# Attention on one core: the two halves of each row maximum joined on GpSimd, the two transposes of a head pair placed behind different product groups, the store of finished pairs issued later

## The chip, the cores and the metric

The kernel runs on one core of a Trainium2 chip. The metric is the device time of one execution in microseconds, the median of several runs. The engines are named as the profile names them: PE (TensorE matmul; PEld is its weight load), DVE (VectorE), ACT (ScalarE), POOL (GpSimd) and SP (SyncE, which here only issues DMAs).

## What is computed

The reference is a layer norm, then attention and a feed-forward block with ternary weights side by side, and a residual sum. Only the attention is touched by the change:

```python
q = (x @ Wq.T).reshape(B, S, H, Hd)      # B, S, H, Hd = 8, 1024, 16, 16
k = (x @ Wk.T).reshape(B, S, H, Hd)
v = (x @ Wv.T).reshape(B, S, H, Hd)
energy = jnp.einsum('bqhd,bkhd->bhqk', q, k)
attn = jax.nn.softmax(energy / jnp.sqrt(jnp.float32(D)), axis=-1)
out = jnp.einsum('bhqk,bkhd->bqhd', attn, v).reshape(B, S, D)
...
x = x + _L0_attn_ref(xn, ...) + _L0_ffn_ref(xn, ...)
```

## The kernel before

The program has two parts. `part_a` makes the layer norm, the projections and the feed-forward block, writes Q, K and V for every head to HBM, and leaves the residual sum in `Y`. `part_b` is the attention. It takes the 128 heads two at a time: 64 **pairs**, written as 16 iterations (`NIT`) of four pairs (`UN`).

One pair is 8 steps (`STEPS`, counted by t). PE's program, written out by hand in `body` (L1099 on), takes two steps together; this text calls such a stretch a **group** and names it by its first step: group 0, 2, 4 and 6 of a pair. In each group PE issues, in a fixed order:

- eight score matmuls (`score_slot`, L1046), each 512 columns into one of three banks of `ps_scores`; ACT turns each into probabilities with one `Exp` (`exps`, L931);
- eight matmuls for the row maxima (`max_slot`, L176) of a later pair, each into one of four banks of `ps_maxima`; DVE takes the maximum of each over 512 keys (L983) into `max_halves`. These are the **slots** 0 to 31 of a pair. They run one to two pairs ahead: in group 0 and group 2 of pair j stand slots 16 to 31 of pair j+1, in groups 4 and 6 slots 0 to 15 of pair j+2 (`lead`, L836);
- three blocks of products with V (`products`, L1066), two steps behind (`LAG`): block 0 after the third maxima matmul, block 1 in the middle, block 2 at the end.

Each slot is the maximum over half the keys. DVE joins the halves of a pair (`join`, L990: 128x32 to `max_cols`, 128x16) at the start of group 4 (`TURN` is 4). PE transposes the result to rows (`turn_cols`, L1074), ACT copies them out of `ps_maxima` (`copy_rows`, L938), POOL splits them into a high and a low part (`rows`, L894 and L896), and SP writes these four times with small DMAs into the next pair's `q_stack` (`place_rows`, L163). The first score matmul of the next pair waits for these DMAs (`rows_placed`, in `score_slot`).

The finished output of pair j-1 goes the other way. ACT copies `ps_out` to `o_t` before the first `Exp` of step 2 (`copy_o`, L952); block 0 of group 2 waits for that (`o_copied`). In group 4 PE transposes `o_t` with four matmuls (`turn_o`, L1081), directly behind `turn_cols`; both stand in `turns` (L1085), behind block 0. ACT copies the result (`copy_turned`, L945), DVE takes the reciprocal of the sums (`reciprocal`, L997, in step 5), and POOL normalises (`norm_o`, L902), adds into `Y` (L914) and, after every fourth pair, stores (L918). In POOL's program `rows` of pair n+2 stand ahead of `norm_o` of pair n.

The two transposes borrow two banks of `ps_maxima`. `FIRST` = 3 and `max_bank` (L820) make both borrowed banks stand together behind slot 2: slots 3 and 4 wait until the slot two before them is taken (not four before), and slots 5 and 6 wait for `rows_copied` and `out_copied`. `turn_o` itself waits until slot 0 is taken.

```python
if n == FIRST + 2:
    waitp(pe, rows_copied, it, j - 2, 1, 1)
elif n == FIRST + 3:
    waitp(pe, out_copied, it, j - 2, 1, 0)
else:
    before = n - 2 if n in (FIRST, FIRST + 1) else n - 4
```

Of the kernel before, what the change touches and what calls it, by code (L numbers as in the profile page):

```python
# [54 lines left out]
FIRST = 3  # L55
# [710 lines left out]
def part_b(nc, qk_d, v_d, out, shared):  # L766
    with ExitStack() as ctx:
# [19 lines left out]
        turned = sb("turned", [P, 2 * NT, VC])  # L787
        on = sb("o_norm", [P, 2 * NT, HD])
# [15 lines left out]
        out_copied = sem("out_copied")  # L804
        o_normed = sem("o_normed")
# [14 lines left out]
        def max_bank(j, i):  # L820

            return (2 * (j - 1) + (i if i < FIRST else i + 2)) % 4

        def cols_bank(j):

            return (2 * (j + 1) + FIRST) % 4

        def out_bank(j):

            return (2 * (j + 1) + FIRST + 1) % 4  # L830

# [54 lines left out]
        def _(pool):  # L886
            for r in range(EARLY_PAIRS, UN):
                nc.gpsimd.memset(ks[r][:].bitcast(F32), 1.0).then_inc(stacks_set, 1)

            def rows(n):  # L890

                pool.wait_ge(rows_copied, n)
                wait(pool, rows_placed[(n - 1) % 2], 0, 0, 64 * ((n - 1) // 2 + 1))
                nc.gpsimd.tensor_copy(mhi[:], mneg[:]).then_inc(row_hi_ready, 1)  # L894
                pool.wait_ge(row_hi_ready, n + 1)
                nc.gpsimd.tensor_tensor(mlo[:], mneg[:], mhi[:].bitcast(F32), ALU.subtract).then_inc(row_lo_ready, 1)  # L896
# [7 lines left out]

            rows(1)
            for n in range(PAIRS):
                b, g, j = n // (2 * UN), n // UN % 2, n % UN
                if n + 2 < PAIRS:
                    rows(n + 2)
                norm_o(n)  # L910

                pool.wait_ge(o_normed, n + 1)
                yv = Y[:, 2 * b + g, :, j * 2 * HD:(j + 1) * 2 * HD].rearrange("p (q t) c -> p t q c", q=2)
                nc.gpsimd.tensor_tensor(yv, yv, on[:].rearrange("p (t q a) c -> p t q (a c)", q=2, a=2),  # L914
                                        ALU.add).then_inc(y_added, 1)
                if j == UN - 1:
                    pool.wait_ge(y_added, n + 1)
                    pool.dma_start(out[b, :, g * P:(g + 1) * P].rearrange("(t p) c -> p t c", p=P),  # L918
                                   Y[:, 2 * b + g]).then_inc(y_stored, 16)
# [4 lines left out]
        def _(act):  # L924
# [29 lines left out]
            def body(it, first, last):  # L954
                for j in range(UN):
                    for t in range(STEPS):
                        if t == LAG and not (first and j == 0):

                            copy_o(it, j - 1)
                        if t != TURN:  # L960
                            exps(it, j, t, range(4))
                        else:
                            exps(it, j, t, range(3))
                            if not (last and j == UN - 1):
                                copy_rows(it, j + 1)
                            if not (first and j == 0):
                                copy_turned(it, j - 1)
                            exps(it, j, t, range(3, 4))

# [6 lines left out]
        def _(dve):  # L976

            def maxima(it, j, i):

                for n in (2 * i, 2 * i + 1):  # L980
# [4 lines left out]

            def join(it, j):

                waitp(dve, maxima_taken, it, j, SLOTS, -2 * AHEAD)
                waitp(dve, cols_turned, it, j, 1, 0)
                nc.vector.tensor_reduce(mcol[:].rearrange("p (a n) -> p a n", a=2), joined(mpart, j % 2), AX_X,  # L990
                                        ALU.max).then_inc(cols_ready, 1)
# [9 lines left out]
            def body(it, first, last):  # L1001
                for j in range(UN):
                    for t in range(STEPS):
                        ahead, g = lead(t)
                        maxing = not (last and j + ahead >= UN)
                        more = not (last and j == UN - 1)
                        if t == TURN and more:
                            join(it, j + 1)
# [6 lines left out]
                        if t == TURN + 1 and not (first and j == 0):  # L1015
                            reciprocal(it, j - 1)
# [5 lines left out]
        def _(pe):  # L1022
            def max_slot(it, j, n):
# [5 lines left out]
                if n == FIRST + 2:  # L1029
                    waitp(pe, rows_copied, it, j - 2, 1, 1)  # L1030
                elif n == FIRST + 3:
                    waitp(pe, out_copied, it, j - 2, 1, 0)
                else:
                    before = n - 2 if n in (FIRST, FIRST + 1) else n - 4
# [36 lines left out]
            def turn_cols(it, j):  # L1071

                waitp(pe, cols_ready, it, j, 1, 1)
# [3 lines left out]
            def turn_o(it, j):  # L1077

                waitp(pe, o_copied, it, j, 1, 1)
# [4 lines left out]

            def turns(it, j, first, last):  # L1085

                if not (last and j == UN - 1):
                    turn_cols(it, j + 1)
                if last and j + 2 >= UN:
                    waitp(pe, out_copied, it, j, 1, -1)  # L1090
                else:
                    waitp(pe, maxima_taken, it, j, SLOTS, SLOTS + FIRST - 2 - 2 * AHEAD)
                if not (first and j == 0):
                    turn_o(it, j - 1)
# [8 lines left out]
            def body(it, first, last):  # L1103
                for j in range(UN):
                    for t in range(0, STEPS, 2):
# [19 lines left out]
                        if t == TURN:  # L1125
                            turns(it, j, first, last)
# [5 lines left out]
                        product(1)  # L1132
                        score_slot(it, j, 4 * t + 6)
# [9 lines left out]
            pe.wait_ge(out_copied, PAIRS - 1)  # L1143
# [36 lines left out]
```

## Time and profile before

| what | before |
|---|---|
| median of 3 runs | 1726.96 us (1725.95 to 1727.94) |
| the profiled execution, its own time | 1723.96 us |
| its span | 1722.2 us |
| granted TensorE clock, mean | 0.993 |
| PE busy | 1685.7 us (98%) |
| DVE busy | 1517.6 us (88%) |
| ACT busy | 1377.9 us (80%) |
| POOL busy | 201.9 us (12%) |

The shares are means over two parts with different limits. `part_a` ends, and the pairs begin, at about 437 us; from there on DVE's slices all read nine tenths or more until the last pairs. Times in the trace are microseconds from the start of the span. A row of the order of time merges instructions of one kind that follow one another; "x8" behind it is their count, and its length runs from the start of the first to the end of the last. A busy PE is not PE at its peak, so where PE waits is read from its weight loads (PEld).

### The profile page before, as it was taken

How to read it: one execution, taken by the hardware profiler on the slowest of the kernel's cores; microseconds unless marked ns; L12 is line 12 of the kernel's file. 1: busy time of each engine (PE TensorE's matmuls, PEld its weight loads, DVE VectorE, ACT ScalarE, POOL GpSimd, SP SyncE). 2: the span in 40 equal slices, each digit the busy share in tenths (PEclk: the TensorE clock that was granted, in tenths of full speed). 3: DMA queues.
4: the chain of work that ended last, by engine and by line, in shares of the span. 5: the costliest groups of instructions: out<-in, count | busy, mean ns of one | idle time of the engine just before them, and what ended most of it. 6: DMA issues, size and time to landing. Idle time of an engine off the chain costs nothing.

```text
span 1722.2 us, 42709 instructions
## 1 busy us (share of the span) xinstructions
PE 1685.7 (98%) x15044; PEld 922.2 (54%) x15044; DVE 1517.6 (88%) x2770; ACT 1377.9 (80%) x2683; POOL 201.9 (12%) x346
## 2 busy tenths in 40 slices
PE   6999999989999999999999999999999999999998
PEld 5899888877444444444444444444444444444443
DVE  7655666566999999999999999999999999999991
ACT  5655665554688888888898888898888889888897
POOL 2111011100011010101101111101111110111011
PEclk9999999999899999999999999999999999999999
DMA  4344434443211112211212121212221221211110
GB/s 148 118 128 146 130 117 129 141 136 99 71 48 58 46 57 54 67 49 58 57 45 65 56 62 45 57 46 64 56 61 46 58 57 52 68 49 58 46 36 14
DMA packets 79090, 124.67 MB, mean 72 GB/s; under 512 B 11488, under 2 KB 47712, under 8 KB 78944
## 3 DMA queue, kind: packets, MB, share of 16 engines
q1 hardware_dynamic: 76640, 114.21, 22.6%
q0 software_dynamic: 2304, 8.39, 1.6%
q8 instruction: 107, 1.75, 0.4%
q14 instruction: 39, 0.32, 0.1%
HBM read 70.65 MB, written 50.86 MB: 71 GB/s over the span
## 4 chain that ended last, share of the span: by engine, by line
PE 51%; DVE 15%; issue 8%; DVEq 1%; POOL 0%; ACT 0%
PE ps_out L1066 21%; DVE max_halves L983 15%; PE ps_scores L1046 15%; PE ps_maxima L176 12%; PE ps_maxima L1081 2%; DVEq L99 1%; PE ps_maxima L1074 0%; DVE max_cols L990 0%; DVEq L114 0%; POOL out L918 0%; POOL Y L914 0%; POOL o_norm L902 0%; ACT o_t L952 0%; DVE rec L997 0%; ACT turned L945 0%
## 5 line engine op out<-in xcount | busy, mean ns | idle before, releaser
L983 DVE TENSOR_REDUCE max_halves<-ps_maxima 128x1 f32<-128x512 f32 x2008 | 1222.6, 682 | 7.9 <-PE ps_maxima L176 1.0
L931 ACT ACTIVATE probs<-ps_scores 128x512 f32<-128x512 f32 x2048 | 1081.9, 600 | 122.8 <-PE ps_scores L1046 100.3
L1046 PE MATMUL ps_scores<-q_stack,k_stack 50*128 50x512 f32 x2048 | 715.1, 442 | 1.1 <-PEq L181 1.1
L176 PE MATMUL ps_maxima<-k_stack,q_stack 48*128 48x512 f32 x2008 | 677.5, 442 | 1.2 <-DVE max_halves L983 1.1
L1066 PE MATMUL ps_out<-probs,v_tile 128*17 128x344 f32 (+3 forms) x8192 | 592.2, 384 | 0.0
L1046 PEld LDWEIGHTS ps_scores<-q_stack,k_stack 50*128 50x128 f32 x2048 | 326.8, 185 | 236.2 <-ACT probs L931 185.3
L176 PEld LDWEIGHTS ps_maxima<-k_stack,q_stack 48*128 48x128 f32 x2008 | 312.7, 185 | 165.9 <-DVE max_halves L983 157.5
L1066 PEld LDWEIGHTS ps_out<-probs,v_tile 128*17 128x17 f32 x8192 | 163.2, 96 | 261.7 <-issue 229.1
L413 ACT ACTIVATE hf<-psA,b1c 128x512 f32<-128x512 f32 x128 | 88.8, 694 | 140.9 <-PE psA L639 139.6
L894 POOL CAST max_hi<-max_neg 16x128 fp32r<-16x128 f32 x63 | 17.6, 279 | 881.3 <-ACT max_neg L938 881.3
L561 DVE TENSOR_TENSOR hl<-hf,hh 128x512 fp32r<-128x512 f32 x128 | 84.1, 687 | 11.9 <-ACT hh L414 11.9
L606 DVE TENSOR_TENSOR Y<-psA,Y 128x256 f32 (+1 forms) x64 | 24.2, 420 | 78.4 <-PE psA L722 78.4
L414 ACT ACTIVATE hh<-psA,b1c 128x512 fp32r<-128x512 f32 x128 | 88.9, 694 | 0.0
L370 POOL TENSOR_TENSOR Y<-xin,b2b 128x256 f32 (+1 forms) x64 | 48.3, 785 | 319.2 <-DMA xin<-x 309.5
L639 PE MATMUL psA<-xt_hi,w1q 128*128 128x512 f32 x256 | 83.4, 408 | 1.7 <-DVE xt_lo L500 1.7
L639 PE MATMUL psA<-xt_lo,w1q 128*128 128x512 f32 x256 | 82.3, 403 | 0.0
L722 PE MATMUL psA<-w2q,hh 128*128 128x256 f32 x512 | 72.5, 284 | 0.0
L722 PE MATMUL psA<-w2q,hl 128*128 128x256 f32 x512 | 70.6, 280 | 0.0
L902 POOL TENSOR_TENSOR o_norm<-turned,rec 128x256 f32<-128x256 f32 x64 | 39.7, 621 | 237.7 <-DVE rec L997 237.7
L722 PEld LDWEIGHTS psA<-w2q,hh 128*128 128x128 f32 x512 | 64.7, 188 | 1.6 <-issue 1.6
L722 PEld LDWEIGHTS psA<-w2q,hl 128*128 128x128 f32 x512 | 64.6, 188 | 0.0
L639 PEld LDWEIGHTS psA<-xt_lo,w1q 128*128 128x128 f32 x256 | 49.4, 193 | 12.3
(84 smaller groups left out, 1008.8 us busy)
## 6 DMA issues: line engine op xcount, KB each, us to landing
qk_parts<-qk_st SPq DMA_DIRECT2D x128, 256.0 KB
q_stack<-qk_parts SPq DMA_DIRECT2D x128, 128.0 KB
k_stack<-qk_parts SPq DMA_DIRECT2D x128, 128.0 KB
v_pairs<-v_st SPq DMA_DIRECT2D x16, 544.0 KB, 6.8
v_tile<-v_pairs SPq DMA_DIRECT2D x64, 136.0 KB
xin<-x SPq DMA_DIRECT2D x16, 512.0 KB, 7.2
q_stack<-qk_parts SPq DMA_DIRECT2D x128, 64.0 KB
k_stack<-qk_parts SPq DMA_DIRECT2D x128, 64.0 KB
```

Source lines behind the costliest of these rows:

```text
L176: return nc.tensor.matmul(bank, q_stack[rows, qt * P:(qt + 1) * P], k_stack[rows, kh * BANK:(kh + 1) * BANK], start=True, stop=True)
L370: op = nc.gpsimd.tensor_tensor(y_tile(it, u, t), xin[:, u, t, :].rearrange("p (h c) -> p h c", h=DH), b2b[:].rearrange("p (h c) -> p h c", ...
L413: nc.scalar.activation(hf[:, f % 4, :], bank, ACT.Relu, bias=b1c[:, f:f + 1])
L414: nc.scalar.activation(hh[:, f, :], bank, ACT.Relu, bias=b1c[:, f:f + 1]).then_inc(h_ready, 1)
L561: nc.vector.tensor_tensor(hl[:, f, :], hf[:, f % 4, :], hh[:, f, :].bitcast(F32), ALU.subtract).then_inc(hl_ready, 1)
L639: mm = nc.tensor.matmul(ps[:, (f + 2) % 4, :], w1q[:, h, f * P:(f + 1) * P], xt[part][:, h, :], start=(n == 0), stop=(n == 3))
L722: mm = nc.tensor.matmul(ps[:, t // 2, t % 2 * D:(t % 2 + 1) * D], hid[:, f, t * P:(t + 1) * P], w2q[:, f, :], start=(n == 0), stop=(n == 2 ...
L902: nc.gpsimd.tensor_tensor(on[:], turned[:, :, 0:HD], rec[:].unsqueeze(2).broadcast_to([P, 2 * NT, HD]), ALU.mult).then_inc(o_normed, 1)
L931: nc.scalar.activation(pr[:, t % NP, s, :], sc[:, score_bank(it, j, 4 * t + s), :], ACT.Exp, scale=1.0 / D ** 0.5).then_inc(probs_ready, 1)
L983: nc.vector.tensor_reduce(mpart[:, j % 2, s:s + 1], mx[:, max_bank(j, n), :], AX_X, ALU.max).then_inc(maxima_taken, 1)
L1046: nc.tensor.matmul(sc[:, score_bank(it, j, s), :], ks[r][rows, kt * P:(kt + 1) * P], qs[r][rows, qh * BANK:(qh + 1) * BANK], start=True, s ...
L1066: mm = nc.tensor.matmul(po[32 * g:32 * g + VC, cols], vt[:, r, t, a * VC:(a + 1) * VC], pr[:, t % NP, 2 * qh + a, cols], start=(t == 0 and ...
```

## The change

It makes four edits, all in `part_b`:

1. `join` leaves DVE. POOL does it with three instructions on 128x16: upper half minus lower half, the maximum of that and zero, and the sum with the lower half (new tile `max_above`, new semaphore `above_ready`). In POOL's program it stands behind `norm_o` and the addition into `Y` of the pair before, and `rows` behind it. DVE gets a wait for `cols_ready` ahead of slot 0.
2. The two transposes come apart. `turn_o` goes from group 4 to group 2, behind block 0; `turn_cols` stays in group 4 and goes from behind block 0 to behind block 1. The banks they borrow come apart too: one behind slot 5 (`COLS_AT` = 6), one behind slot 26 (`OUT_AT` = 27). Only three slots at a time are then held to "the slot three before is taken", and slot 9 waits for `rows_copied`, slot 30 for `out_copied`.
3. ACT's copies follow: `copy_turned` to step 2 (behind three of its four `Exp`), `copy_rows` to step 5 (behind two). DVE's reciprocal goes from step 5 to step 3, right behind slot 31.
4. The store of every fourth pair is issued behind `join` and `rows` of pair n+2.

```diff
-FIRST = 3
+COLS_AT = 6
+OUT_AT = 27
...
-        def max_bank(j, i):
-
-            return (2 * (j - 1) + (i if i < FIRST else i + 2)) % 4
+        def max_bank(j, n):
+
+            return (2 * j + n + (n >= COLS_AT) + (n >= OUT_AT)) % 4
...
+            def join(n):
+
+                halves = joined(mpart, n % 2)
+                part = above[:].rearrange("p (a n) -> p a n", a=2)
+                pool.wait_ge(maxima_taken, SLOTS * n - 2 * AHEAD)
+                nc.gpsimd.tensor_tensor(part, halves[:, :, :, 1], halves[:, :, :, 0],
+                                        ALU.subtract).then_inc(above_ready, 1)
+                pool.wait_ge(above_ready, 2 * n - 1)
+                nc.gpsimd.tensor_scalar(above[:], above[:], 0.0, None, ALU.max).then_inc(above_ready, 1)
+                pool.wait_ge(above_ready, 2 * n)
+                pool.wait_ge(cols_turned, n)
+                nc.gpsimd.tensor_tensor(mcol[:].rearrange("p (a n) -> p a n", a=2), halves[:, :, :, 0], part,
+                                        ALU.add).then_inc(cols_ready, 1)
...
             for n in range(PAIRS):
-                if n + 2 < PAIRS:
-                    rows(n + 2)
                 norm_o(n)
...
                                         ALU.add).then_inc(y_added, 1)
+                if n + 2 < PAIRS:
+                    join(n + 2)
+                    rows(n + 2)
                 if j == UN - 1:
                     pool.wait_ge(y_added, n + 1)
                     pool.dma_start(out[b, :, g * P:(g + 1) * P].rearrange("(t p) c -> p t c", p=P),
...
-                        if t != TURN:
-                            exps(it, j, t, range(4))
-                        else:
+                        if t == LAG:
                             exps(it, j, t, range(3))
-                            if not (last and j == UN - 1):
-                                copy_rows(it, j + 1)
                             if not (first and j == 0):
                                 copy_turned(it, j - 1)
                             exps(it, j, t, range(3, 4))
+                        elif t == TURN + 1:
+                            exps(it, j, t, range(2))
+                            if not (last and j == UN - 1):
+                                copy_rows(it, j + 1)
+                            exps(it, j, t, range(2, 4))
+                        else:
+                            exps(it, j, t, range(4))
...
+                if i == 0:
+
+                    waitp(dve, cols_ready, it, j, 1, -1)
...
-            def join(it, j):
-
-                waitp(dve, maxima_taken, it, j, SLOTS, -2 * AHEAD)
-                waitp(dve, cols_turned, it, j, 1, 0)
-                nc.vector.tensor_reduce(mcol[:].rearrange("p (a n) -> p a n", a=2), joined(mpart, j % 2), AX_X,
-                                        ALU.max).then_inc(cols_ready, 1)
...
-                        if t == TURN + 1 and not (first and j == 0):
+                        if t == LAG + 1 and not (first and j == 0):
                             reciprocal(it, j - 1)
...
-                if n == FIRST + 2:
-                    waitp(pe, rows_copied, it, j - 2, 1, 1)
-                elif n == FIRST + 3:
-                    waitp(pe, out_copied, it, j - 2, 1, 0)
+                if n == COLS_AT + 3:
+                    waitp(pe, rows_copied, it, j, 1, -1)
+                elif n == OUT_AT + 3:
+                    waitp(pe, out_copied, it, j, 1, -1)
                 else:
-                    before = n - 2 if n in (FIRST, FIRST + 1) else n - 4
+                    before = n - 3 if n in range(COLS_AT, COLS_AT + 3) or n in range(OUT_AT, OUT_AT + 3) else n - 4
...
                         product(0)
-                        if t == TURN:
-                            turns(it, j, first, last)
+                        if t == LAG and not (first and j == 0):
+                            turn_o(it, j - 1)
...
                         product(1)
+                        if t == TURN and not (last and j == UN - 1):
+                            turn_cols(it, j + 1, last)
```

PE's program before, in group 4, from the third maxima matmul of the group to the end of block 1 (`max_cols` are the joined maxima, `o_t` the finished output; what an instruction waits for stands in brackets):

```order
L176 MATMUL ps_maxima<-k_stack,q_stack 128x512 [waits maxima_taken]
L1066 MATMUL ps_out<-probs,v_tile 17x344 [waits probs_ready]
L1066 MATMUL ps_out<-probs,v_tile 17x344 x3
L1074 MATMUL ps_maxima<-ident,max_cols 16x128 [waits cols_ready]
L1081 MATMUL ps_maxima<-ident,o_t 128x128 [waits o_copied,maxima_taken]
L1081 MATMUL ps_maxima<-ident,o_t 128x128 x3
L176 MATMUL ps_maxima<-k_stack,q_stack 128x512 [waits maxima_taken]
L1046 MATMUL ps_scores<-q_stack,k_stack 128x512 [waits probs_ready] x2
L176 MATMUL ps_maxima<-k_stack,q_stack 128x512 [waits maxima_taken]
L176 MATMUL ps_maxima<-k_stack,q_stack 128x512 [waits rows_copied]
```

The same stretch of group 4 with the change, from block 0 to the maxima matmuls behind `turn_cols` (L177 are now the maxima, L1061 the scores, L1081 the products, L1091 `turn_cols`):

```order
L1081 MATMUL ps_out<-probs,v_tile 17x344 x3
L177 MATMUL ps_maxima<-k_stack,q_stack 128x512 [waits maxima_taken]
L1061 MATMUL ps_scores<-q_stack,k_stack 128x512 [waits probs_ready] x2
L177 MATMUL ps_maxima<-k_stack,q_stack 128x512 [waits maxima_taken] x2
L1061 MATMUL ps_scores<-q_stack,k_stack 128x512 [waits probs_ready]
L1081 MATMUL ps_out<-probs,v_tile 17x168 x4
L1081 MATMUL ps_out<-probs,v_tile 17x176 [waits probs_ready]
L1081 MATMUL ps_out<-probs,v_tile 17x176 x3
L1091 MATMUL ps_maxima<-ident,max_cols 16x128 [waits cols_ready,maxima_taken]
L1061 MATMUL ps_scores<-q_stack,k_stack 128x512 [waits probs_ready]
L177 MATMUL ps_maxima<-k_stack,q_stack 128x512 [waits maxima_taken] x2
```

`turn_o` is gone from this group, and `turn_cols` has moved behind three more maxima matmuls and the eight products of block 1.

POOL's program with the change, for one pair in the middle (`rec` is DVE's reciprocal; L898 to L904 are the new `join`):

```order
L919 TENSOR_TENSOR o_norm<-turned,rec 128x256 [waits y_added,rec_ready]
L930 TENSOR_TENSOR Y<-Y,o_norm 128x4x2x32 [waits o_normed]
L898 TENSOR_TENSOR max_above<-max_halves 128x16 [waits maxima_taken]
L901 TENSOR_SCALAR max_above<-max_above 128x16 [waits above_ready]
L904 TENSOR_TENSOR max_cols<-max_halves,max_above 128x16 [waits cols_turned,above_ready]
L911 CAST max_hi<-max_neg 16x128 [waits rows_placed0,rows_copied]
L913 TENSOR_TENSOR max_lo<-max_neg,max_hi 16x128 [waits row_hi_ready]
L937 DMA out<-Y 128x8x128 [waits y_added]
```

Before, the cast and the subtraction of `rows` stood ahead of `o_norm`, and the store came right behind the addition into `Y`; now the join stands behind `o_norm` and that addition, which wait for DVE's reciprocal.

## Rows read from the trace of the kernel before

**Rows 1.** The page: busy us, share of the span and instructions of each engine.
```profile
PE 1685.7 (98%) x15044; PEld 922.2 (54%) x15044; DVE 1517.6 (88%) x2770; ACT 1377.9 (80%) x2683; POOL 201.9 (12%) x346
```
**Rows 2.** Busy time by stretch: window, length, engines (instructions), granted clock, DMA.
```profile
1000.00:1500.00 500.00, 498.84 (x4959) 220.98 (x4957) 494.22 (x855) 447.24 (x880) 58.48 (x107) 1.00 0.19 56
```
**Rows 3.** Order of time, DVE, just over one pair: start, length, what, count.
```profile
988.40 0.19 DVE L990 TENSOR_REDUCE max_cols<-max_halves 128x16 f32<-128x32 f32 x1
988.51 5.17 DVE L983 TENSOR_REDUCE max_halves<-ps_maxima 128x1 f32<-128x512 f32 x8
993.59 0.24 DVE L997 RECIPROCAL rec<-turned 128x16 f32<-128x16 f32 x1
993.75 14.42 DVE L983 TENSOR_REDUCE max_halves<-ps_maxima 128x1 f32<-128x512 f32 x24
1008.29 0.19 DVE L990 TENSOR_REDUCE max_cols<-max_halves 128x16 f32<-128x32 f32 x1
```
**Rows 4.** Order of time, PEld, groups 2 and 4; in brackets the idle before, and releaser.
```profile
1002.46 0.18 PEld L1046 LDWEIGHTS ps_scores<-q_stack,k_stack 50*128 50x128 f32 x1 [0.56 <-ACT probs L931]
...
1003.35 0.13 PEld L1066 LDWEIGHTS ps_out<-probs,v_tile 128*17 128x17 f32 x8 [0.32 <-ACT o_t L952]
...
1007.22 0.18 PEld L1046 LDWEIGHTS ps_scores<-q_stack,k_stack 50*128 50x128 f32 x1 [0.56 <-ACT probs L931]
...
1008.82 0.09 PEld L1074 LDWEIGHTS ps_maxima<-ident,max_cols 128*16 128x16 f32 x1 [0.57 <-DVE max_cols L990]
1009.15 0.42 PEld L1081 LDWEIGHTS ps_maxima<-ident,o_t 128*128 128x128 f32 x4 [0.24 <-DVE max_halves L983]
1009.74 0.18 PEld L176 LDWEIGHTS ps_maxima<-k_stack,q_stack 48*128 48x128 f32 x1 [0.18 <-DVE max_halves L983]
```
**Rows 5.** Order of time, PEld, first loads of group 6 and the next group 0.
```profile
1013.07 0.18 PEld L1046 LDWEIGHTS ps_scores<-q_stack,k_stack 50*128 50x128 f32 x1 [0.56 <-ACT probs L931]
...
1017.72 0.18 PEld L1046 LDWEIGHTS ps_scores<-q_stack,k_stack 50*128 50x128 f32 x1 [0.56 <-issue]
```
**Rows 6.** Order of time, PE, the transposing matmuls of the same pair.
```profile
1008.82 0.28 PE L1074 MATMUL ps_maxima<-ident,max_cols 128*16 128x128 f32 x1
1009.15 0.66 PE L1081 MATMUL ps_maxima<-ident,o_t 128*128 128x128 f32 x4
```
**Rows 7.** Order of time, POOL, one pair.
```profile
1009.51 0.28 POOL L894 CAST max_hi<-max_neg 16x128 fp32r<-16x128 f32 x1 [14.18 <-ACT max_neg L938]
1009.88 0.45 POOL L896 TENSOR_TENSOR max_lo<-max_neg,max_hi 16x128 fp32r<-16x128 f32 x1
1013.81 0.62 POOL L902 TENSOR_TENSOR o_norm<-turned,rec 128x256 f32<-128x256 f32 x1 [3.48 <-DVE rec L997]
1014.51 0.73 POOL L914 TENSOR_TENSOR Y<-Y,o_norm 128x256 f32<-128x256 f32 x1
```
**Rows 8.** Order of time, SP's queue, first and last of the four DMAs that place rows.
```profile
1010.35 0.70 SPq L163 DMA_DIRECT2D q_stack<-max_hi  x1
...
1012.50 0.63 SPq L163 DMA_DIRECT2D q_stack<-max_lo  x1
```
**Rows 9.** DMA in the stretch 1014.10 to 1014.90: packets moved.
```profile
DMA packets 0, 0.00 MB, mean 0 GB/s; under 512 B 0, under 2 KB 0, under 8 KB 0
```
**Rows 10.** Order of time, ACT: copies of group 2 and 4, one undisturbed group.
```profile
1002.61 0.61 ACT L952 ACTIVATE o_t<-ps_out 128x512 f32<-128x512 f32 x1
1003.09 3.10 ACT L931 ACTIVATE probs<-ps_scores 128x512 f32<-128x512 f32 x6
...
1009.20 0.25 ACT L938 ACTIVATE max_neg<-ps_maxima 16x128 f32<-16x128 f32 x1
1009.84 0.40 ACT L945 ACTIVATE turned<-ps_maxima 128x272 f32<-128x272 f32 x1 [0.39 <-PE ps_maxima L1081]
...
1018.25 4.38 ACT L931 ACTIVATE probs<-ps_scores 128x512 f32<-128x512 f32 x8 [0.27 <-PE ps_scores L1046]
```
**Rows 11.** Groups by line: count, busy us, mean ns, idle before; the joins.
```profile
L990 DVE TENSOR_REDUCE max_cols<-max_halves 128x16 f32<-128x32 f32 x63 | 11.7, 186 | 7.1
```

More of the change, by code:

```diff
@@ L787, in part_b @@
         turned = sb("turned", [P, 2 * NT, VC])
+        above = sb("max_above", [P, 2 * NT])
         on = sb("o_norm", [P, 2 * NT, HD])
@@ L804, in part_b @@
         out_copied = sem("out_copied")
+        above_ready = sem("above_ready")
         o_normed = sem("o_normed")
@@ L818, in score_bank @@
             return ((UN * it + j) * SLOTS + s) % NS
-        def max_bank(j, i):
-            return (2 * (j - 1) + (i if i < FIRST else i + 2)) % 4
+        def max_bank(j, n):
+            return (2 * j + n + (n >= COLS_AT) + (n >= OUT_AT)) % 4
         def cols_bank(j):
-            return (2 * (j + 1) + FIRST) % 4
+            return (2 * (j + 2) + COLS_AT) % 4
         def out_bank(j):
-            return (2 * (j + 1) + FIRST + 1) % 4
+            return (2 * (j + 1) + OUT_AT + 1) % 4
         def products_done(t):
@@ L903, in norm_o @@
                                         ALU.mult).then_inc(o_normed, 1)
+            join(1)
             rows(1)
@@ L1005, in body @@
                         maxing = not (last and j + ahead >= UN)
-                        more = not (last and j == UN - 1)
-                        if t == TURN and more:
-                            join(it, j + 1)
                         if first and j == 0 and t < LEAD:
@@ L1069, in products, with turn_cols @@
                 mm.then_inc(pv_mm, 1)
-            def turn_cols(it, j):
+            def turn_cols(it, j, last):
+                if not (last and j == UN - 1):
+                    waitp(pe, maxima_taken, it, j + 1, SLOTS, COLS_AT - 3 - 2 * EARLY_TWOS)
                 waitp(pe, cols_ready, it, j, 1, 1)
@@ L1077, in turn_o @@
             def turn_o(it, j):
+                if isinstance(it, int) and UN * it + j + 2 >= PAIRS:
+                    pe.wait_ge(maxima_taken, SLOTS * (PAIRS - 1) - 2 * AHEAD)
+                    waitp(pe, out_copied, it, j, 1, 0)
+                else:
+                    waitp(pe, maxima_taken, it, j + 2, SLOTS, OUT_AT - 3 - 2 * EARLY_TWOS)
                 waitp(pe, o_copied, it, j, 1, 1)
@@ L1083, in turn_o @@
                 mm.then_inc(o_turned, 1)
[L1085 to L1094, printed above, removed]
             def maxima_of(j, t, first, last):
@@ L1142, in _ @@
                 products(NIT - 1, UN - 1, STEPS - LAG, block)
-            pe.wait_ge(out_copied, PAIRS - 1)
             turn_o(NIT - 1, UN - 1)
```

## The prediction

> **What bounds the kernel now.** I read the page's busy shares first, then busy time by stretch, then one pair in order of time on each engine. Over the whole span PE shows 98% and DVE 88% [rows 1]; among the pairs alone, at full clock, DVE is busy 494.2 of 500 us and PE 498.8, ACT 447.2 [rows 2]. PE's busy time is no measure of its work, so DVE is the first suspect, and PE and ACT must be weighed by their order of time. The reader should see three engines within a few per cent of one another, so that a stall taken from one soon meets the next.
>
> One pair takes 1008.29 - 988.40 = 19.89 us [rows 3]. DVE's part of it: 24 reductions undisturbed take 14.42 us; less the length of the last, which is about 0.68 (two starts are then (14.42 - 0.68) / 23 = 0.597 apart), 32 slots need 19.10. Three things are added. The join: the 24th reduction starts at 993.75 + 23 x 0.597 = 1007.49 and would be followed at 1008.09, but the join starts at 1008.29, because it must see the last maximum written, and the next slot 0.11 later: 0.31 in all. The reciprocal: 993.59 to 993.75, 0.16. And hunger: from 988.51 to 993.59 are 5.08 us for eight slots that need 4.78, so 0.30 goes to waiting for PE. The sum is 19.87.
>
> Why PE is late there stands in its loads. Groups 6 and 0 take 4.65 us each (1013.07 to 1017.72 is one [rows 5]), group 2 takes 1007.22 - 1002.46 = 4.76, group 4 takes 1013.07 - 1007.22 = 5.85 [rows 4, 5]. DVE needs 8 x 0.597 = 4.78 per group, so in three groups PE keeps up, and in group 4 it loses 1.2 us: `turn_cols` loads at 1008.82, `turn_o` stands until 1009.15 and the next maxima load until 1009.74, both put down to DVE [rows 4]. With two of four banks lent out at once, PE and DVE wait for each other.
>
> **The change, part by part.**
>
> *The join leaves DVE*, 63 of them [rows 11]: 0.31 us a pair. DVE's new wait ahead of slot 0 is for a join a whole pair back; it costs nothing, unless POOL falls a pair behind. DVE's least is then 19.10 + 0.16 = 19.26 a pair, 0.63 under today.
>
> *The transposes apart.* With one bank lent at a time, PE may run three slots ahead of DVE, 1.8 us, where it had two. `turn_o` in group 2 finds its input ready, since block 0 just ahead of it waits for the same copy (at 1003.35, "ACT o_t" [rows 4]); its bank, that of slot 23, is long taken by then, so the 0.24 and 0.18 that PE stood for DVE are gone. What remains of the 1.2 us is the transposes themselves: at least the loads, 0.42 + 0.09 = 0.51 [rows 4], at most the matmuls from first start to last end, 0.66 + 0.28 = 0.94 [rows 6]. Their middle is 0.73; I take 0.8, a little nearer the upper end, since no row shows the matmuls behind running beside the transposes. PE: 4 x 4.65 + 0.8 = 19.4 (19.1 to 19.54).
>
> *ACT's copies.* `copy_turned` (0.40) joins `copy_o` (1003.09 - 1002.61 = 0.48) in group 2. ACT there needs 4.38 for eight `Exp`, 0.27 for the gap in which it waits for the group's first scores [rows 10], and 0.88: 5.53, against PE's 4.65 + 0.6 = 5.25. In group 4 `copy_rows` adds 0.25 to 4.65: 4.90, against about 4.85. Three score banks let ACT lag; today group 2 has 5.13 of ACT work in 4.76 and PE doesn't stretch. So I charge half of 0.28 + 0.05: 0.17 (nothing to 0.33). `copy_turned` needs `turn_o`, which ends about when the third `Exp` does, so it stands at most some tenths; slot 30, which waits for it, comes two microseconds later.
>
> *POOL's chain and the rows.* This is where a new wait can arise. Slot 31 starts at X (1007.49 here). Reciprocal X + 0.60; `norm_o` 0.33 later (1013.81, with the reciprocal at 993.59 + 19.89 = 1013.48 [rows 3, 7]); the addition 0.70 later, over after 0.73 [rows 7]: X + 2.36. Then three POOL instructions on 128x16, which the trace doesn't have. The nearest rows are the cast and the subtraction on 16x128: from one start to the next 0.36, and 0.45 + 0.08 = 0.53 for the second [rows 7]. So 1.08 to 1.60, `max_cols` at X + 3.44 to 3.96. I take the middle. PE reaches `turn_cols` behind 12 of the group's 16 score and maxima matmuls and two of its three product blocks, about 0.7 x 4.65 = 3.3 us after its start, and X is 0.27 after it today (1007.22), so `max_cols` comes 3.7 to 4.2 us after that start, and PE may stand some tenths; DVE has three slots in hand meanwhile.
>
> From there to the next pair: `turn_cols` 1008.82, `copy_rows` 1009.20, POOL 1009.51, first DMA 1010.35, last 1012.50 [rows 4, 7, 8, 10], and from 1014.10 on no packet moves [rows 9], so the rows are placed 5.3 to 6.0 us after `turn_cols` (the upper end is an estimate that leaves 0.7 us after the last packet). The next pair's first scores may then start at X + 0.06 + 8.74 to 9.96. Today they start at 1017.72, X + 10.23, so at today's pace this chain has 0.2 to 1.4 us to spare. From a pair's first load (1017.72 - 19.89 = 997.83) to X are 9.66 us, so the chain alone allows a pair in 18.5 to 19.7 us, middle 19.1. It is a third limit close to the other two.
>
> *The store* (16 of them) moves behind `rows`, where POOL waits for the next reciprocal: nothing. If that cover were gone, its issue would fall on the next `norm_o`, not on the join of the same pair.
>
> **The sum.** PE is the largest: 19.4 + 0.17 = 19.57, over DVE's 19.26 and the chain's middle 19.1. That is 0.32 a pair less. Of the 64 pairs 62 repeat in this way: 20 us. The profiled execution's own time is 1723.96, so 1704; the median of the runs is 3 us longer, so 1707. With the bounds of the transposes and of ACT's charge, 19.1 to 19.87: 1678 and 1726 would be the far ends, but DVE's 19.26 cuts the lower one at 1727 - 62 x 0.63 = 1688.
>
> **The rivals.**
>
> *DVE becomes the whole bound* (19.3): PE and ACT fit inside its 19.26, which needs transposes at the cost of their loads. For it: PE's 4.65 includes some waits. Against: today it is never under 4.65. Time 1727 - 62 x 0.59 = 1690.
>
> *The separate transpose costs PE a second halt.* Before, `turn_cols` and `turn_o` stood together between products, which use 17 columns of the array, and maxima, which use 48 rows: the array changed its use twice in group 4. Now each stands alone, and one change is added per pair. If each such change lets PE run dry for the length of one transposing matmul, 0.28 [rows 6], the pair takes 19.57 + 0.28 = 19.85, and the time is 1727 - 62 x 0.04 = 1724: no change. The rows can't exclude it, as every halt around the transposes today is put down to DVE. The Trainium skill has this as a rule ("TensorEngine Tiling (Array Packing)", Key Properties: changing the tiling mode, not just the tile, drains the TensorE); by that rule this rival would hold.
>
> *The chain through POOL decides, and the kernel is slower.* Place: the first score matmul of a pair, standing for `rows_placed`. Point from which it decides for worse: X + 10.23 is passed when the three joins take over 10.23 - 2.36 - 0.06 - 5.3 to 6.0 = 1.8 to 2.5 us. POOL's longest comparable row is the addition with its permuted pattern, 0.73 + 0.08 [rows 7]; three of these are 2.43, and with 5.65 for the rest the pair takes 9.66 + 2.36 + 0.06 + 2.43 + 5.65 = 20.16, 0.27 over today: 1727 + 62 x 0.27 = 1744. Against it: 16 elements per partition, not 256. For it: the pattern is strided, and in this case ACT also stands at `copy_rows` with two `Exp` behind it.
>
> **How the numbers follow.** About 0.2% (3.5 us) is what can be told from no change. The forecast (1694 to 1720) gets 0.57, DVE alone 0.18, the second halt 0.11, the chain 0.14. The range leaves out the worse half of the chain's cases and what lies under DVE's least: 1688 to 1732. Faster: the first two, 0.75, less a little for forecasts that miss, 0.74; same 0.12; slower 0.14.
>
> **What would show it.** Right: no join on DVE; its reductions 0.597 apart through group 4 and only tenths lost around `turn_o`; group 4 near 4.9 us, group 2 near 5.3; joins on POOL 0.36 to 0.53 apart; the first scores of a pair not standing for a DMA. Wrong: `turn_cols` or the first scores standing half a microsecond or more, a group 6 or 0 longer than 4.65 because ACT is late, or gaps behind each transpose in which nothing is late.

## The result and the profile after

The changed kernel takes 1701.45 us (median of 4 runs, 1698.89 to 1702.11) against 1727.43 us before: ratio 0.9849, 95% interval 0.9833 to 0.9864, so 26 us less. The forecast was 1707 (1688 to 1732), 20 us less. The profiled execution has its own time of 1701.6 us, a span of 1699.8 us and a granted clock of 0.992.

Busy time of the engines over the span, from the page after:

```profile
PE 1663.4 (98%) x15044; PEld 919.5 (54%) x15044; DVE 1502.7 (88%) x2707; ACT 1382.4 (81%) x2683; POOL 242.2 (14%) x535
```

and between 1000 and 1500 us (columns as in [rows 2]):

```profile
1000.00:1500.00 500.00, 498.11 (x5060) 224.14 (x5058) 498.04 (x847) 457.94 (x898) 76.36 (x188) 1.00 0.20 56
```

DVE has 63 instructions fewer (2707 for 2770) and is busy 498.0 of 500 us, where it was 494.2. POOL has the 189 of the new join, and takes 40 us more over the whole run. The granted clock reads 1.00 in this stretch before and after.

The order of time on DVE over one pair:

```profile
984.34 14.54 DVE L1008 TENSOR_REDUCE max_halves<-ps_maxima 128x1 f32<-128x512 f32 x24
998.80 0.24 DVE L1015 RECIPROCAL rec<-turned 128x16 f32<-128x16 f32 x1
998.96 12.67 DVE L1008 TENSOR_REDUCE max_halves<-ps_maxima 128x1 f32<-128x512 f32 x21
```

The join is gone, and the reciprocal is the only break. The eight slots that took 5.08 us to their reciprocal [rows 3] no longer stand out. A regular pair now takes 19.42 us (the median distance between two reciprocals), 0.48 less than the 19.90 of before by the same measure. DVE's own need is 19.26, so 0.16 of hunger (DVE waiting for PE) is left, where it was 0.30. Medians over the pairs show where: DVE's slots start 0.60 us apart, but slot 27, the first behind `turn_o`, starts 0.68 after slot 26, and slot 8, the first behind the group with `turn_cols`, 0.66 after slot 7.

PE's weight loads over one pair, the first of each group and those around the transposes:

```profile
988.43 0.18 PEld L1061 LDWEIGHTS ps_scores<-q_stack,k_stack 50*128 50x128 f32 x1 [0.56 <-issue]
...
993.07 0.18 PEld L1061 LDWEIGHTS ps_scores<-q_stack,k_stack 50*128 50x128 f32 x1 [0.56 <-ACT probs L950]
...
994.67 0.42 PEld L1103 LDWEIGHTS ps_maxima<-ident,o_t 128*128 128x128 f32 x4 [0.57 <-DVE max_halves L1008]
995.26 0.18 PEld L177 LDWEIGHTS ps_maxima<-k_stack,q_stack 48*128 48x128 f32 x1 [0.17 <-DVE max_halves L1008]
...
995.84 0.18 PEld L177 LDWEIGHTS ps_maxima<-k_stack,q_stack 48*128 48x128 f32 x1 [0.28 <-DVE max_halves L1008]
...
998.34 0.18 PEld L1061 LDWEIGHTS ps_scores<-q_stack,k_stack 50*128 50x128 f32 x1 [0.56 <-ACT probs L950]
...
1001.63 0.09 PEld L1091 LDWEIGHTS ps_maxima<-ident,max_cols 128*16 128x16 f32 x1 [0.29 <-DVE max_halves L1008]
1001.84 0.18 PEld L1061 LDWEIGHTS ps_scores<-q_stack,k_stack 50*128 50x128 f32 x1
...
1003.20 0.18 PEld L1061 LDWEIGHTS ps_scores<-q_stack,k_stack 50*128 50x128 f32 x1 [0.56 <-ACT probs L950]
...
1007.84 0.18 PEld L1061 LDWEIGHTS ps_scores<-q_stack,k_stack 50*128 50x128 f32 x1 [0.56 <-DMA q_stack<-max_lo]
```

Groups 0 and 6 take 4.64 us as before, group 2 takes 5.27 (4.76 before), group 4 takes 4.86 (5.85 before [rows 4, 5]). `turn_o` costs 0.59 from its first load to the next maxima load, `turn_cols` 0.21.

POOL's chain of the same pair, and the copies on ACT:

```profile
999.12 0.62 POOL L919 TENSOR_TENSOR o_norm<-turned,rec 128x256 f32<-128x256 f32 x1 [15.46 <-DVE rec L1015]
999.82 0.73 POOL L930 TENSOR_TENSOR Y<-Y,o_norm 128x256 f32<-128x256 f32 x1
1000.51 0.22 POOL L898 TENSOR_TENSOR max_above<-max_halves 128x16 f32<-128x16 f32 x1
1000.82 0.24 POOL L901 TENSOR_SCALAR max_above<-max_above 128x16 f32<-128x16 f32 x1
1001.14 0.22 POOL L904 TENSOR_TENSOR max_cols<-max_halves,max_above 128x16 f32<-128x16 f32 x1
```

```profile
993.23 0.61 ACT L971 ACTIVATE o_t<-ps_out 128x512 f32<-128x512 f32 x1
993.71 1.60 ACT L950 ACTIVATE probs<-ps_scores 128x512 f32<-128x512 f32 x3
995.37 0.40 ACT L964 ACTIVATE turned<-ps_maxima 128x272 f32<-128x272 f32 x1
```

The three joins are 0.31 to 0.32 us apart, under the bound of 0.36 to 0.53; `max_cols` is there at 1001.14 + 0.22 = 1001.36, 0.27 before PE loads it. ACT's `copy_turned` stands for nothing.

One thing is new. Five pairs are longer than the regular 19.42 us, by 0.25 to 1.19, in all 3.7 us; before, none was. In the longest, PE stands for the DMA that places the rows:

```profile
1086.69 0.49 PE L1061 MATMUL ps_scores<-q_stack,k_stack 50*128 50x512 f32 x1 [1.08 <-DMA q_stack<-max_lo]
```

SP's queue and POOL's store ahead of it:

```profile
1080.80 0.70 SPq L164 DMA_DIRECT2D q_stack<-max_hi  x1
...
1082.27 1.13 SPq L164 DMA_DIRECT2D q_stack<-max_hi  x1
1083.45 0.64 SPq L164 DMA_DIRECT2D q_stack<-max_lo  x1
```

```profile
1080.72 0.95 POOL L937 DMA_DIRECT2D out<-Y  x1
```

The store is issued 0.08 us before the four DMAs of the rows. Between 1082 and 1087 us it moves 0.52 MB on its own queue, and one packet of the queue that the profile calls `instruction` (here called a fetch, 8 or 16 KB) falls there too:

```profile
q0 software_dynamic: 144, 0.52, 35.9%
q8 instruction: 1, 0.02, 1.1%
```

SP's third issue takes 1.13 us instead of the 0.64 of a pair without a store, and the first scores wait until 1086.69, 3.24 us after the last issue began.

The store by itself doesn't make a pair long, though. A regular pair has the same long issue (first line below), and the second longest pair has no store near its rows, only a fetch between 1568 and 1575 us:

```profile
1004.59 1.12 SPq L164 DMA_DIRECT2D q_stack<-max_hi  x1
...
1574.07 0.49 PE L1061 MATMUL ps_scores<-q_stack,k_stack 50*128 50x512 f32 x1 [1.02 <-DMA q_stack<-max_lo]
...
q8 instruction: 1, 0.02, 1.2%
```

The trace has 15 pairs (of 60 counted) with a store ahead of their rows. In 9 no fetch starts within 4 us of the rows' first issue, and none of these is long; of the other 6, four are long. Of the 45 without a store, 29 have no such fetch and none is long; of the other 16, one is. A second trace of the same kernel, taken for the last experiment, has the same five long pairs, again all with a fetch. So no long pair is without a fetch, and with a store a fetch goes with late rows more often (4 of 6 against 1 of 16). This is a coincidence read from two traces; no run removed the fetches, so what delays the rows stays open.

### The profile page after: what moved, and what is told of

It reads as the page before. It is cut to its first block, busy times and chain, and to the rows that moved or that the text cites. A ratio compares the mean times of both kernels' runs of the same rounds, so it can differ in the third digit from the quotient of the medians.

```text
span 1699.8 us, 42902 instructions
## 1 busy us (share of the span) xinstructions
PE 1663.4 (98%) x15044; PEld 919.5 (54%) x15044; DVE 1502.7 (88%) x2707; ACT 1382.4 (81%) x2683; POOL 242.2 (14%) x535
## 4 chain that ended last, share of the span: by engine, by line
PE 72%; DMA 1%; SPq 1%; issue 0%; POOL 0%; ACT 0%; DVE 0%; POOLq 0%
PE ps_out L1081 31%; PE ps_scores L1061 21%; PE ps_maxima L177 17%; PE ps_maxima L1103 2%; DMA q_stack<-max_lo 1%; SPq L164 1%; PE ps_maxima L1091 1%; ACT probs L950 0%; POOL max_lo L913 0%; POOL max_hi L911 0%; POOL out L937 0%; POOL Y L930 0%; ACT max_neg L957 0%; POOL o_norm L919 0%; ACT o_t L971 0%
## 5 line engine op out<-in xcount | busy, mean ns | idle before, releaser
L1061 PE MATMUL ps_scores<-q_stack,k_stack 50*128 50x512 f32 x2048 | 707.4, 445 | 4.4 <-DMA q_stack<-max_lo 3.2
L177 PE MATMUL ps_maxima<-k_stack,q_stack 48*128 48x512 f32 x2008 | 677.7, 437 | 0.0
L1081 PE MATMUL ps_out<-probs,v_tile 128*17 128x344 f32 (+3 forms) x8192 | 593.6, 385 | 0.0
L1061 PEld LDWEIGHTS ps_scores<-q_stack,k_stack 50*128 50x128 f32 x2048 | 326.9, 185 | 231.0 <-ACT probs L950 164.5
L177 PEld LDWEIGHTS ps_maxima<-k_stack,q_stack 48*128 48x128 f32 x2008 | 321.4, 186 | 156.0 <-DVE max_halves L1008 140.9
L1081 PEld LDWEIGHTS ps_out<-probs,v_tile 128*17 128x17 f32 x8192 | 163.4, 96 | 252.7 <-issue 219.2
L640 PEld LDWEIGHTS psA<-xt_hi,w1q 128*128 128x128 f32 x256 | 47.6, 192 | 13.2 <-issue 3.2
```

The costliest lines, as they stand in the source:

```text
L177: return nc.tensor.matmul(bank, q_stack[rows, qt * P:(qt + 1) * P], k_stack[rows, kh * BANK:(kh + 1) * BANK], start=True, stop=True)
L640: mm = nc.tensor.matmul(ps[:, (f + 2) % 4, :], w1q[:, h, f * P:(f + 1) * P], xt[part][:, h, :], start=(n == 0), stop=(n == 3))
L1061: nc.tensor.matmul(sc[:, score_bank(it, j, s), :], ks[r][rows, kt * P:(kt + 1) * P], qs[r][rows, qh * BANK:(qh + 1) * BANK], start=True, s ...
L1081: mm = nc.tensor.matmul(po[32 * g:32 * g + VC, cols], vt[:, r, t, a * VC:(a + 1) * VC], pr[:, t % NP, 2 * qh + a, cols], start=(t == 0 and ...
```

## The experiments

The theory after the first look was that PE now sets the pace at 19.41 us a pair, DVE needing 19.26; the rivals are given with each run. Each ratio is to the kernel before, run beside it on the same chip (medians 1726 to 1728 us). Below, "regular pair" is the median distance between two reciprocals in the profiled execution, and "long pairs" are those over 0.15 us longer.

### Which edit made the gain: the join back on DVE

```diff
-                    join(n + 2)          # on GpSimd
...
+                        if t == LAG + 1 and not (last and j == UN - 1):
+                            join(it, j + 1)
                         if t == LAG + 1 and not (first and j == 0):
                             reciprocal(it, j - 1)
```

> The changed kernel with the join put back on VectorE, directly behind slot 31 and ahead of the reciprocal; all else as changed. Theory (PE now sets the pace at 19.41 us a pair, VectorE needs 19.26): VectorE gets 0.31 back, 19.57 a pair, and becomes the bound: 19.57 - 19.41 = 0.16 a pair, 10 us, so about 1711 us. Rival A (the join was the bulk of the gain, 0.31 of about 0.45 a pair): about 1720 us. Rival B (the gain is all from the transposes apart, the join is hidden anyway): about 1701 us.

Measured: 1719.55 us, ratio to before 0.9948 (0.9935 to 0.9962). That is Rival A's number, and 8 us more than the theory's. The order of time on DVE:

```profile
988.57 19.28 DVE L989 TENSOR_REDUCE max_halves<-ps_maxima 128x1 f32<-128x512 f32 x32
1007.97 0.19 DVE L996 TENSOR_REDUCE max_cols<-max_halves 128x16 f32<-128x32 f32 x1
1008.09 0.25 DVE L1003 RECIPROCAL rec<-turned 128x16 f32<-128x16 f32 x1
```

All 32 slots run on one another (19.28 us), the join starts 0.80 us after the last slot started instead of 0.60, and the regular pair takes 19.75: 0.33 more than 19.42, so the whole 0.31 of the join is added, and not the 0.16 by which it exceeds PE's supposed slack. So DVE was not idle behind PE.

The second run moves the join behind the reciprocal, so that its own wait passes beneath it:

```diff
                             reciprocal(it, j - 1)
+                        if t == LAG + 1 and not (last and j == UN - 1):
+                            join(it, j + 1)
```

> As the run before, but with the join behind the reciprocal, so that its own wait for the last maximum (0.20 us) passes under the reciprocal and only its 0.11 remains. Theory: VectorE 19.37 a pair, still under PE's 19.41: about 1701 us. Rival (VectorE is the bound, each 0.11 counts 62 times): about 1708 us.

Measured: 1708.51 us, 0.9899 (0.9884 to 0.9914); regular pair 19.57. The rival's number: even 0.11 us more on DVE costs its full amount (0.15). The two runs also show that some 0.18 a pair (11 us in the medians) hangs on the join's place on DVE alone, ahead of the reciprocal or behind it; it agrees with the 0.20 that the join stands for the last maximum (0.80 instead of 0.60). With the join still on DVE this run saves 0.33 of the 0.48 a pair; the move to POOL is worth the remaining 0.15.

### One edit by itself: only the join on POOL

The kernel before, with `join` as in the change but ahead of `rows`, the transposes together:

```diff
-                        if t == TURN and more:
-                            join(it, j + 1)
...
+                    join(n + 2)          # on GpSimd
                     rows(n + 2)
```

> The kernel before with one edit alone: the join on GpSimd, ahead of the rows; the transposes stay together behind block 0, the reciprocal and the copies where they were. Theory (the edits need one another): the joined maxima come about 0.3 us later than from VectorE, PE stands for them with two banks lent out, so what VectorE saves (0.31 a pair) is given back as hunger: 1721 to 1733 us. Rival (each edit pays by itself): 0.31 x 62 = 19 us less than before, about 1708 us.

Measured: 1715.9 us, 0.9935 (0.992 to 0.995), between the two numbers. Order of time on DVE and PE's loads of the transposes:

```profile
988.32 3.08 DVE L1004 TENSOR_REDUCE max_halves<-ps_maxima 128x1 f32<-128x512 f32 x5 [0.39 <-PE ps_maxima L176]
```

```profile
987.13 0.09 PEld L1086 LDWEIGHTS ps_maxima<-ident,max_cols 128*16 128x16 f32 x1 [0.97 <-POOL max_cols L903]
987.20 0.42 PEld L1093 LDWEIGHTS ps_maxima<-ident,o_t 128*128 128x128 f32 x4
```

PE stands for POOL, DVE goes hungry for 0.39 us at one place, and the regular pair takes 19.71. So 0.31 is saved and 0.12 is given back. The theory's mechanism is there, at a third of its price. With all edits but the join (the first run) a pair saves 0.15; with the join on POOL alone 0.19; both together save 0.48, more than the sum of 0.34. That excess depends on the join's place, though: with the join behind the reciprocal (the second run) the other edits save 0.33, and 0.33 + 0.19 is no less than the whole. The earlier reciprocal and ACT's copies were not moved by themselves.

### Where the store stands

```diff
+                if j == UN - 1:
+                    pool.wait_ge(y_added, n + 1)
+                    pool.dma_start(out[b, :, g * P:(g + 1) * P].rearrange("(t p) c -> p t c", p=P),
+                                   Y[:, 2 * b + g]).then_inc(y_stored, 16)
                 if n + 2 < PAIRS:
                     join(n + 2)
```

> The changed kernel with the store of every fourth pair put back right behind the addition into Y, ahead of the join. Theory: the store's issue (0.95 us, and 0.3 for its wait) delays the join in 15 pairs; the joined maxima now come 0.2 us before PE wants them, so PE stands 0.8 to 1.0 us in each, and the rows are late by as much: 12 to 15 us more, 1711 to 1717 us, less what the three slots in hand absorb. Rival (absorbed): 1701 us.

Measured: 1715.84 us, 0.9935 (0.9922 to 0.9949), 14 us over the changed kernel. POOL in a pair with a store, and the wait that comes of it:

```profile
1004.86 0.74 POOL L930 TENSOR_TENSOR Y<-Y,o_norm 128x256 f32<-128x256 f32 x1
1005.89 0.95 POOL L934 DMA_DIRECT2D out<-Y  x1 [0.30 <-POOL Y L930]
1006.87 0.22 POOL L898 TENSOR_TENSOR max_above<-max_halves 128x16 f32<-128x16 f32 x1
```

```profile
PE ps_maxima L1091 <- POOL max_cols L904: 16.9, 15, 1.3
```

The join starts 1006.87 - 1004.86 = 2.01 us after the addition instead of 0.69, so 1.32 later, PE stands up to 1.3 us in 15 pairs, and 16 pairs (these and one without a store) are longer, most by 1.14 to 1.18 us, 19.3 us in all against 3.7. The three slots in hand absorb almost nothing; what was to spare is worked out from the later join, below.

### Who sets the pace: DVE lighter, then PE as well

```diff
-  nc.vector.tensor_reduce(mpart[:, j % 2, s:s + 1], mx[:, max_bank(j, n), :], AX_X,
+  nc.vector.tensor_reduce(mpart[:, j % 2, s:s + 1], mx[:, max_bank(j, n), 0:384], AX_X,
```

> The changed kernel with VectorE reducing only 384 of each slot's 512 columns (a quarter of the keys is left out of the row maxima; PE and ScalarE do all their work). Theory D (what the first runs suggest: VectorE still sets the pace, 19.26 us of its own and 0.15 of hunger a pair): the slots take less, the pace passes to PE's own, which is then below 19.41; with its groups at 4.6 and 0.8 for the transposes some 19.1 to 19.3 a pair, about 1682 to 1695 us. Theory P (PE's own work is the 19.41): 1698 to 1701 us.

Measured: 1692.43 us, 0.9797 (0.9781 to 0.9813), theory D's range. The first loads of the groups 2, 4, 6, 0 and of the next group 2:

```profile
990.33 0.18 PEld L1061 LDWEIGHTS ps_scores<-q_stack,k_stack 50*128 50x128 f32 x1 [0.56 <-ACT probs L950]
...
995.47 0.18 PEld L1061 LDWEIGHTS ps_scores<-q_stack,k_stack 50*128 50x128 f32 x1 [0.56 <-ACT probs L950]
...
1000.33 0.18 PEld L1061 LDWEIGHTS ps_scores<-q_stack,k_stack 50*128 50x128 f32 x1 [0.56 <-ACT probs L950]
...
1004.98 0.18 PEld L1061 LDWEIGHTS ps_scores<-q_stack,k_stack 50*128 50x128 f32 x1 [0.56 <-DMA q_stack<-max_lo]
...
1009.63 0.18 PEld L1061 LDWEIGHTS ps_scores<-q_stack,k_stack 50*128 50x128 f32 x1 [0.56 <-ACT probs L950]
```

The groups take 5.14, 4.86, 4.65 and 4.65. Only group 2 became shorter, by 0.13; a pair takes 19.28 us. So with DVE out of the way PE's own pace is 19.28, DVE's own by its rows is 19.26, and together they take 19.42: neither alone is the bound. DVE needs 4.78 in each group, PE 4.65 in two of them and more in the others, and PE may run only three or four slots ahead; the 0.14 is what they lose to each other, on DVE's side behind the two transposes (slots 27 and 8, above).

With PE's maxima matmuls narrower too (384 columns of keys instead of 512):

> As the run before, and PE's maxima matmuls also only 384 columns wide (the same quarter of the keys left out). Whatever remains over the run before is then PE's own pace. If PE bounds the run before: 0.85 to 1.7 us a pair less (32 slots by 0.027 to 0.053), down to ScalarE's 18.6 or so, 1645 to 1665 us. If ScalarE or the chain of the rows bounds the run before, no difference to it.

Measured: 1674.07 us, 0.9685 (0.9668 to 0.9701), regular pair 18.99. It falls, so PE did bound the run before; but by 0.29 a pair, where at least 0.85 was expected. The expectation took the narrower matmul's whole saving for PE's. In the trace a score matmul, still 512 wide, starts with a maxima matmul and outlasts it:

```profile
1000.93 0.39 PE L1069 MATMUL ps_scores<-q_stack,k_stack 50*128 50x512 f32 x1
1000.93 0.33 PE L185 MATMUL ps_maxima<-k_stack,q_stack 48*128 48x384 f32 x1
```

So a narrower maxima matmul alone saves little in this order; what bounds 18.99 was not tried.

### The slower rival: POOL's chain made later

```diff
+                    nc.gpsimd.tensor_tensor(spare[:, 1], spare[:, 0], spare[:, 0], ALU.add)
                     join(n + 2)
```

> The changed kernel with one more GpSimd addition (128x256, into a spare tile, about 0.7 to 0.8 us) between the addition into Y and the join of every pair. It tests the slower rival of the prediction, the chain through GpSimd. Theory: the joined maxima are 0.2 us ahead of PE's need, and the rows land just as the next pair's first scores want them; so every pair grows by 0.5 to 0.8 us: 1732 to 1751 us, slower than the kernel before. Rival (the slots in hand absorb it): under 1710 us.

Measured: 1726.49 us, 0.9996 (0.9984 to 1.0008): the whole gain is gone, but no more than that. The added instruction puts the join 0.57 us later, and the load of `turn_cols` stands for it; group 4 runs from 991.50 to 996.75:

```profile
994.84 0.22 POOL L905 TENSOR_TENSOR max_cols<-max_halves,max_above 128x16 f32<-128x16 f32 x1
```

```profile
991.50 0.18 PEld L1065 LDWEIGHTS ps_scores<-q_stack,k_stack 50*128 50x128 f32 x1 [0.56 <-ACT probs L954]
...
995.18 0.09 PEld L1095 LDWEIGHTS ps_maxima<-ident,max_cols 128*16 128x16 f32 x1 [0.67 <-DVE max_halves L1012]
...
996.75 0.18 PEld L1065 LDWEIGHTS ps_scores<-q_stack,k_stack 50*128 50x128 f32 x1 [0.56 <-ACT probs L954]
```

It takes 5.25 instead of 4.86, and the regular pair 19.85 instead of 19.42. Of 0.57 us, 0.43 come out at the end. The wait is put down to DVE, but DVE's slot was long taken; `max_cols` ends at 995.06, 0.12 before the load. So a load that stands for `max_cols` follows its end by 0.12, and of the 0.27 in the changed kernel only 0.15 was to spare: 0.57 - 0.15 = 0.42, the 0.43 that came. The early store fits too: 1.32 later less 0.15 is 1.17. The slower rival's place was therefore `turn_cols`, not the first scores.

### The rows earlier: another place for the transpose, or two DMAs

First, the join ahead of the normalisation on POOL, and `turn_cols` again behind block 0:

```diff
-COLS_AT = 6
+COLS_AT = 3
...
+                if n + 2 < PAIRS:
+                    join(n + 2)
                 norm_o(n)
...
+                        if t == TURN and not (last and j == UN - 1):
+                            turn_cols(it, j + 1, last)
                         maxima(3)
```

> The changed kernel with GpSimd's join ahead of the normalisation, and the transpose of the joined maxima again behind block 0 of group 4 (its bank borrowed behind slot 2, copy_rows in step 4). Theory: the rows land 1.5 us earlier, so the five pairs that grew by 0.25 to 1.2 us (3.7 us together) shrink to the regular length: about 1698 us. Rival: the joined maxima come too late for this place, PE stands for GpSimd in each pair: 1705 us or more.

Measured: 1707.47 us, 0.9885 (0.9868 to 0.9901), slower than the changed kernel by 6 us. No long pair is left, as the theory had it, but the regular pair takes 19.56. The time is in the rival's range, though not for its reason: PE doesn't stand for POOL. PE's loads of group 4, which runs from 1001.32 to 1006.32:

```profile
1002.92 0.09 PEld L1092 LDWEIGHTS ps_maxima<-ident,max_cols 128*16 128x16 f32 x1 [0.57 <-DVE max_halves L1009]
1003.13 0.18 PEld L177 LDWEIGHTS ps_maxima<-k_stack,q_stack 48*128 48x128 f32 x1
...
1003.83 0.18 PEld L177 LDWEIGHTS ps_maxima<-k_stack,q_stack 48*128 48x128 f32 x1 [0.40 <-DVE max_halves L1009]
```

The second maxima matmul behind the transpose stands 0.40 us for DVE: with one bank lent it may be only three slots ahead, and here it runs into that at once. The group takes 5.00 instead of 4.86.

Second, the changed kernel with two DMAs for the rows instead of four:

```diff
-    for a in range(2):
-        for n, part in enumerate((mhi, mlo)):
-            row = HALF * a + MROW + n
-            eng.dma_start(q_stack[row:row + 1, :].bitcast(F32),
-                          part[a * NT:(a + 1) * NT, :].bitcast(F32)).then_inc(done, 16)
+    for n, part in enumerate((mhi, mlo)):
+        eng.dma_start(q_stack[MROW + n:MROW + n + HALF + 1:HALF, :].bitcast(F32),
+                      part[:].bitcast(F32)).then_inc(done, 16)
```

> The changed kernel, but the rows are placed with two DMAs (both heads of a pair in one, high parts and low parts) where there were four, so SyncE issues some 1.3 us less and the last one lands about that much earlier. Theory (the few long pairs are rows that land late; the regular pair is bound by PE and VectorE together): no pair over the regular 19.42 us, 3.7 us less in all, about 1697 to 1698 us. Rival (the long pairs come from something else, or two larger DMAs take as long): as the changed kernel, 1701 us.

and, beside it on the same chip, the changed kernel:

> The changed kernel once more, as the measure for the run before on the same chip: 1701 us, with a handful of pairs 0.25 to 1.2 us longer than 19.42 us.

Measured: 1697.26 us, 0.9832 (0.9815 to 0.9848) against 1700.84 us, 0.9854 (0.9836 to 0.9871). The regular pair is 19.43 in both; the long pairs are none against five, 3.3 us in all, and the medians are 3.6 us apart. The intervals overlap, so it is the pairs, not the ratio, that settle it. SP's queue with two DMAs:

```profile
1002.75 0.57 SPq L162 DMA_DIRECT2D q_stack<-max_hi  x1
1003.37 0.55 SPq L162 DMA_DIRECT2D q_stack<-max_lo  x1
```

The last is issued 0.62 us after the first, where it was 2.15 [rows 8]. The stores and the fetches are still there, but the rows are through before the first scores want them. It is the fastest of the versions that do the whole work.

## Why the prediction was right, and where it was not

**Right in sign and time, and in the main in mechanism.** 20 us were forecast, 26 came: 0.48 a pair over 62 pairs is 30 us, less 3.7 for the long pairs. Of the steps:

- *The join on DVE is worth 0.31 a pair*: with it back on DVE in the same place a pair costs 0.33 more. Right; but 0.18 of it was the wait, which a place behind the reciprocal saves without POOL.
- *One bank lent at a time ends the hunger*: it fell from 0.30 to 0.16 a pair. Right in kind; "DVE's least" was not reached.
- *The transposes cost PE 0.8*: from load to load they take 0.59 + 0.21 = 0.80 in the kernel after. With DVE out of the way group 2 is 5.14 and group 4 is 4.86 against 4.65, that is 0.49 + 0.21 = 0.70 of PE's own, inside the bounds.
- *ACT's charge of 0.17*: this is the term that was mis-sized. `copy_turned` stood for nothing, PE's groups 0 and 6 stayed at 4.64, and the groups with the copies are no longer than PE and DVE explain. It was 0 as far as the rows show. The misreading is in [rows 10]: 4.38 is the length of a merged row in which ACT also waits a little, not what eight `Exp` need. Its eight `Exp` start 0.48 to 0.50 us apart, but twice 0.66 and 0.69, so eight need about 3.9, and ACT's group 2 is 3.9 + 0.27 + 0.88 = 5.05, under PE's 5.25.
- *"PE is the largest"* failed as a way to add up. PE alone would make a pair of 19.28 (19.4 forecast), DVE alone 19.26; I took the larger and put ACT on top. What the runs showed in its place is 0.14 between two engines of nearly equal load, which the busy shares don't show. By luck the errors partly cancel: 0.12 too much for PE and 0.17 for ACT against nothing for the 0.14. So 19.57 was forecast and 19.42 measured, 0.15 x 62 = 9 us; the long pairs, which were not forecast, take 3.7 of it back, and the time is 5.5 us under the forecast.
- *The joins on POOL take 1.08 to 1.60*: 0.85, under the lower bound, since 16 elements a partition cost 0.31 to 0.32 from one start to the next against 0.36 for 128. So `max_cols` was in time, with 0.15 us to spare.
- *The store costs nothing*: right where nothing else moves, since nine pairs with a store and no fetch are regular. I looked at what waits on POOL behind its issue, and not at its half megabyte, which now moves while the rows are placed, nor at the fetches of instructions. Four of the five long pairs have both (2.6 us), one a fetch alone (1.1 us).

**The rivals.** DVE alone as the bound (19.3) did not come about, though DVE was closer to the bound than I had it. The second halt of the array was priced at 0.28 for the one change that is added per pair; `turn_cols` costs 0.21 in its new place with everything, and the sum of both transposes is what was taken for them without a halt. The rule named there may hold, but its cost lies inside the 0.8. The chain through POOL was the right thing to fear, but its place and point were off. I had it decide at the first scores, once the joins take 1.8 to 2.5 us; with 0.57 more ahead of them, 0.85 + 0.57 = 1.42 us, PE stands at `turn_cols` and the whole gain is gone already.

## What to carry to other kernels

When two engines need nearly the same time for a period but not in the same places, the period can be longer than either (here 19.42 from 19.28 and 19.26); the size of it is found by making one of them lighter, not from busy shares. Before a small operation is moved off the fullest engine, try it behind an instruction there that needn't wait: here that alone saved 0.18 of the join's 0.33. If it is moved, it saves its full price only if the place where its result is wanted moves back as well: the join on POOL alone saved 0.19 a pair of the 0.31. Of a moved DMA its data count as well as its issue: ask what else is on the DMA queues while they move, the program's own instructions included.

## What was not expected of the hardware

- GpSimd's instructions on 128x16 took 0.22 to 0.24 us each and 0.31 to 0.32 from one start to the next, with a wait on the one before in between.
- A store of 512 KB issued from GpSimd just ahead of four DMAs of 4 KB on SP's queue lengthened one of SP's issues from 0.64 to 1.13 us, in 13 of 15 pairs, mostly without harm. The five pairs whose rows came late, the worst in time for a start 3.24 us after the last issue began, all had a fetch of 8 or 16 KB of instructions among the rows; that it delays them is not shown. With two such DMAs, no pair was late.
- Maxima matmuls of 384 columns instead of 512 saved 0.29 us a pair for 32 of them, under 0.01 us each, beside score matmuls of 512 that start with them.
